# W gate and W up split by block of columns: 512, 512 and 352 instead of 384, 512 and 480

## The chip, the cores and the metric

The kernel runs on one core of one Trainium2 chip. The metric is the device time of one execution in microseconds (us); three runs of the kernel before gave 1096.69, 1098.86 and 1099.15. Engines are called PE (TensorE, the matrix engine; PEld is its weight load), DVE (VectorE), ACT (ScalarE), POOL (GpSimd) and SP (SyncE).

## The reference, cut to what matters

The input x has 128 sequences of 32 tokens of 512 numbers, so 4,096 tokens, in fp32. Two residual layers follow each other; the change lies in the second.

```python
# layer 0: base product, a router that picks 2 of 8 experts, low-rank experts
x = x + x @ W.T + 2.0 * lora(x, gates)            # D = 512, E = 8, rank 16

# layer 1: a gated MLP, F = 1376, each product with a low-rank term of the sequence's own adapter (1 of 16)
gate = x @ W_gate.T + 0.5 * (x @ A_gate.T) @ B_gate.T     # 512 -> 1376
up   = x @ W_up.T   + 0.5 * (x @ A_up.T)   @ B_up.T       # 512 -> 1376
act  = silu(gate) * up
down = act @ W_down.T + 0.5 * (act @ A_down.T) @ B_down.T # 1376 -> 512
x = x + down
```

## The kernel before

**Numbers in two parts.** The result has to be close to fp32, and PE works here on the type fp32r. So each fp32 operand is kept as a pair of fp32r tiles: `_hi` is the rounded copy (a cast on ACT), `_lo` is what is left (a subtraction on DVE). A product of two such pairs is three matmuls, in the function `product` (L755): hi by hi (L759), hi by lo (L760) and lo by hi (L761).

**Layer 0** runs over 8 chunks of 512 tokens. Its streamed operand is x, with tokens as columns: each matmul streams one row of 512 columns of `x_hi` or `x_lo` per partition, and the stationary operand is a 128 x 128 piece of W0, A0, B0 or, in the router (L773, L774), of `wr_both`. The result goes to DRAM as `x1_scratch`. While this layer runs, the weights of layer 1 come in piece by piece (`PIECES`): POOL loads a piece to a staging tile, ACT makes the hi part, DVE the lo part. W gate and W up stay in SBUF in `wg_hi` and `wg_lo`; the low-rank tables are too large for that, and are written back to DRAM, split, for gathers later.

**Layer 1** runs over 32 tiles of 128 tokens (`slots`: four written out, 28 in a loop of two tiles a turn, four written out for the ends). Here the tokens are the stationary operand, and the weights are streamed. The PE program of slot i, in this order, is

- `low_rank(i)`: 8 matmuls of 256 columns (L824), the tokens by the A tables of the four adapters of the tile;
- `down(i - 2)`: 66 matmuls of 288 columns (L849), the down product of the tile of two slots before;
- for each block fb = 0, 1, 2 of the 1,376 columns, `wide(i, s, fb, 0)` for gate and `wide(i, s, fb, 1)` for up. One call of `wide` is 4 chunks k of 128 inputs, each a `product` of three matmuls, and then two matmuls with `b_sb` (L839, L840) for the low-rank term: 14 matmuls, all as wide as the block. Six calls make 84 matmuls;
- `low_rank_out(i - 2)`: 4 matmuls (L857, L858), after the up call of block 0.

That makes 162 matmuls in a tile, each with a weight load of 128 x 128.

**Where the weights lie.** `wg_hi` has for each of the 4 chunks k one row of 2 x 1376 columns: gate of block 0, up of block 0, gate of block 1, and so on. The row is 11,008 bytes long, so the place of a streamed row relative to a multiple of 2,048 bytes differs from chunk to chunk. In the built program `wg_hi` starts at byte 16,512 of each partition and `wg_lo` at 60,544; the tokens `xs0_hi` start at 130,400, which is 1,376 past a multiple of 2,048. In layer 0 every streamed row of `x_hi` and `x_lo`, and `w0_hi` and `w0_lo` too, start 1,376 past a multiple of 2,048; `hg_hi`, `hg_lo` (streamed by the low-rank product of layer 0) and `wr_both` start 1,504 past one.

**What waits for what.** The first matmul with `b_sb` in a tile waits for `st`, the low-rank factors, that DVE makes from the result of `low_rank` (`t_lo_done`, L836). The gate call of a block waits until ACT has read the bank of two blocks before (`silu_done`), the up call until DVE has (`h1_done`). DVE's part for a block is `hidden` (L690): the product silu(gate) * up (L696) and the turning by 32 x 32 pieces into `y` (L701, and L705 for what is left when the block is no multiple of 128). In slot 0 alone ACT and DVE also split W down, in six pieces that come by DMA through two staging tiles (L507, L540); DVE does that between the `hidden` calls, and ahead of `turn_t(1)`, which makes the `st` of tile 1.

Block sizes and their first columns are set in one line (L27): `FO, FN = (0, 384, 896), (384, 512, 480)`.

Of the kernel before, what the change touches and what calls it, by code (L numbers as in the profile page):

```python
# [12 lines left out]
P = 128  # L13
# [4 lines left out]
F = 1376  # L18
NF = -(-F // P)
FP = NF * P  # L20
KD = D // P
# [2 lines left out]
SUB = N // P  # L24
NT = TOK // P
BPT = P // SEQ
FO, FN = (0, 384, 896), (384, 512, 480)  # L27
NB = len(FN)
DW = D + BPT * R1
DH = DW // 2  # L30
LANG_BIAS, SCALING, LORA_SCALE = 5.0, 2.0, 0.5


WGU_COLS = ((0, 1024), (1024, 1024), (2048, 2 * F - 2048))
OTHERS = ([("agu", h, 0) for h in range(2)] + [("adn", q, 0) for q in range(4)] + [("bdn", 0, 0)]
          + [("bgu", h, fb) for h in range(2) for fb in range(NB)])
N_WGU = KD * 3
# [18 lines left out]
def build(nc, xT, lang, adapter, w0, a0, b0, wr, wgu, wdn, agu, adn, bgu, bdn, out):  # L56
# [14 lines left out]
    def after(eng, semaphore, n):  # L71

        if not isinstance(n, int) or n > 0:
            eng.wait_ge(semaphore, n)

    with ExitStack() as ctx:
        def sb(name, shape, dt=F32, where=ctx):
            return where.enter_context(nc.sbuf_tensor(name, shape, dt))

        def pair(name, shape, where=ctx):  # L80

            return sb(name + "_hi", shape, F32R, where), sb(name + "_lo", shape, F32R, where)

        def sem(name):
            return ctx.enter_context(nc.semaphore(name))

        wg_hi, wg_lo = pair("wg", [P, KD, 2 * F])
        st = sb("st", [P, 2, 2, P], F32R)
        sd = sb("sd", [P, 2, P], F32R)
        t_diag = sb("t_diag", [P, 2, P])  # L90
# [18 lines left out]
        xs = [xs0, xs1]  # L109
# [72 lines left out]
        split_hi_done, split_lo_done = sem("split_hi_done"), sem("split_lo_done")  # L182
# [146 lines left out]
        def _(pool):  # L329
# [18 lines left out]
            def load_piece(n):  # L348
                kind, h, fb = PIECES[n]
                if kind == "wgu":  # L350
                    at, width = WGU_COLS[fb]
                    src = wgu[:, h, at:at + width]
                elif kind == "agu":
                    width, src = 1024, agu[:, 1024 * h:1024 * h + 1024]
                elif kind == "adn":
                    width = 4 * NF * R1
                    src = adn[:, width * h:width * h + width]
                elif kind == "bdn":
                    width, src = 1024, bdn
                else:  # L360
                    width = 2 * FN[fb]
                    src = bgu[h, :, 2 * FO[fb]:2 * FO[fb] + width]
                after(pool, split_lo_done, n + 1 - NSTAGE)
                pool.dma_start(stage[n % NSTAGE][:, 0:width], src).then_inc(stage_landed[n % NSTAGE], 16)

            pool.wait_ge(w0_landed, 16)
            for n in range(NP):
                load_piece(n)
# [42 lines left out]
        def _(act):  # L411
# [12 lines left out]
            for m in range(KD):  # L424
                cols = slice(m * P, (m + 1) * P)
# [4 lines left out]
            def split_hi(n):  # L430
                kind, h, fb = PIECES[n]
                src, dst = stage[n % NSTAGE], parts[n // 2 % 2]
                act.wait_ge(stage_landed[n % NSTAGE], 16 * (n // NSTAGE) + 16)
                if kind != "wgu":
                    after(act, parts_stored[n // 2 % 2], 16 * stored_before(n))
                if kind == "wgu":
                    at, width = WGU_COLS[fb]
                    ins = nc.scalar.copy(wg_hi[:, h, at:at + width], src[:, 0:width])
                elif kind == "agu":
                    ins = nc.scalar.copy(dst[:].rearrange("p (e two r) -> p e two r", two=2, r=2 * R1)[:, :, 0],  # L440
                                         src[:].rearrange("p (e r) -> p e r", r=2 * R1))
                elif kind == "adn":
                    ins = nc.scalar.copy(dst[:, 0:8 * NF * R1].rearrange("p (e two r) -> p e two r", two=2, r=R1)[:, :, 0],
                                         src[:, 0:4 * NF * R1].rearrange("p (e r) -> p e r", r=R1))
                else:
                    width = 1024 if kind == "bdn" else 2 * FN[fb]
                    ins = nc.scalar.copy(dst[:, 0:width], src[:, 0:width])
                ins.then_inc(split_hi_done, 1)
# [87 lines left out]
        def _(dve):  # L536
            G = 12

            def lo(out, x, hi, done):
                nc.vector.tensor_tensor(out, x, hi.bitcast(F32), ALU.subtract).then_inc(done, 1)  # L540
# [9 lines left out]
            for m in range(KD):  # L550
                dve.wait_ge(w0_hi_done, 3 + m)
                cols = slice(m * P, (m + 1) * P)
# [12 lines left out]
            def split_lo(n):  # L565
                kind, h, fb = PIECES[n]
                src, dst = stage[n % NSTAGE], parts[n // 2 % 2]
                dve.wait_ge(split_hi_done, n + 1)
                if kind == "wgu":
                    at, width = WGU_COLS[fb]  # L570
                    lo(wg_lo[:, h, at:at + width], src[:, 0:width], wg_hi[:, h, at:at + width], split_lo_done)
                elif kind == "agu":
                    both = dst[:].rearrange("p (e two r) -> p e two r", two=2, r=2 * R1)
                    lo(both[:, :, 1], src[:].rearrange("p (e r) -> p e r", r=2 * R1), both[:, :, 0], split_lo_done)
                elif kind == "adn":
                    both = dst[:, 0:8 * NF * R1].rearrange("p (e two r) -> p e two r", two=2, r=R1)
                    lo(both[:, :, 1], src[:, 0:4 * NF * R1].rearrange("p (e r) -> p e r", r=R1), both[:, :, 0], split_lo_done)
                else:
                    width = 1024 if kind == "bdn" else 2 * FN[fb]
                    lo(dst[:, 1024:1024 + width], src[:, 0:width], dst[:, 0:width], split_lo_done)  # L580
# [174 lines left out]
        def _(pe):  # L755
            def product(out, w, x, first, last):

                (wh, wl), (xh, xl) = w, x
                nc.tensor.matmul(out, wh, xh, start=first, stop=False, skip_group_check=True)  # L759
                nc.tensor.matmul(out, wh, xl, start=False, stop=False, skip_group_check=True)  # L760
                return nc.tensor.matmul(out, wl, xh, start=False, stop=last, skip_group_check=True)  # L761
# [65 lines left out]

            def wide(i, s, fb, g, summed):

                at = 2 * FO[fb] + g * FN[fb]  # L830
                cols = slice(at, at + FN[fb])
                bank = (gate_ps, up_ps)[g][(s + fb) % 2][:, 0:FN[fb]]
                for k in range(KD):
                    product(bank, (xs[s][0][:, k], xs[s][1][:, k]), (wg_hi[:, k, cols], wg_lo[:, k, cols]), k == 0, False)
                if fb == 0 and g == 0:
                    pe.wait_ge(t_lo_done, i + 1)  # L836
                if g == 0:
                    pe.wait_ge(b_landed[fb], 64 * i + 64)
                nc.tensor.matmul(bank, st[:, 0, g], b_sb[:, cols], start=False, stop=False, skip_group_check=True)  # L839
                nc.tensor.matmul(bank, st[:, 1, g], b_sb[:, cols], start=False, stop=True,  # L840
                                 skip_group_check=True).then_inc(summed, 1)
# [97 lines left out]
```

## Time and profile before

| | |
|---|---|
| runs of the kernel before | 1096.69, 1098.86, 1099.15 us (median 1098.86) |
| the profiled execution | 1096.37 us |
| its span, first to last instruction | 1094.8 us |
| PE busy | 1053.8 us, 96% of the span, 5,888 matmuls |
| DVE, ACT, POOL busy | 497.3, 222.8, 146.5 us |
| mean granted clock of PE | 0.985 |

A row of the timeline gives the start, the duration, the engine and line, and what it writes and reads. PE is pipelined: a matmul of 512 columns is shown with 0.39 us, but the next one starts 0.23 us after it. What a matmul costs in a full stream is the distance from its start to the start of the next, and this is what is meant by its pitch below.

### The profile page before, as it was taken

The numbers are of one execution on the slowest core, as the hardware profiler recorded it, in microseconds if no ns is written. First come the engines' busy times: TensorE is split into PE (matmuls) and PEld (weight loads), VectorE is DVE, ScalarE is ACT, GpSimd is POOL, SyncE is SP. The second block draws the span as 40 slices with busy tenths as digits, with TensorE's granted clock in tenths as the row PEclk, the third lists the DMA queues.
The fourth block names the chain that finished last, engine by engine and source line by source line (L and its number), as shares of the span: only waits on it lengthen the run. The fifth ranks groups of instructions, "written<-read, shape, count | busy, mean of one in ns | idle before, by whom it ended". The sixth has DMA issues, their size and how long they took to land.

```text
span 1094.8 us, 18764 instructions
## 1 busy us (share of the span) xinstructions
PE 1053.8 (96%) x5888; PEld 951.1 (87%) x5888; DVE 497.3 (45%) x1128; ACT 222.8 (20%) x296; POOL 146.5 (13%) x265
## 2 busy tenths in 40 slices
PE   7999999699999999999999999999999999999994
PEld 5777787599999999999999999999999999999984
DVE  5676664544444444444444444444444444444331
ACT  4343321311111111111211111111111111111110
POOL 2010000101111111111111111111111111111111
PEclk9999999899999999999999999999999999999997
DMA  8778647766666666666666666666666666666541
GB/s 279 244 259 325 225 165 228 237 196 199 199 196 199 194 194 191 196 197 194 197 195 195 196 195 196 199 190 189 197 198 195 191 196 194 197 190 195 187 115 39
DMA packets 115359, 217.86 MB, mean 199 GB/s; under 512 B 19841, under 2 KB 73090, under 8 KB 114946
## 3 DMA queue, kind: packets, MB, share of 16 engines
q1 hardware_dynamic: 77682, 126.31, 39.0%
q10 hardware_dynamic: 23040, 46.15, 14.1%
q0 software_dynamic: 14608, 45.04, 12.8%
q8 instruction: 16, 0.26, 0.1%
q14 instruction: 13, 0.11, 0.0%
HBM read 157.52 MB, written 59.90 MB: 199 GB/s over the span
## 4 chain that ended last, share of the span: by engine, by line
PE 90%; DMA 5%; DVE 2%; ACT 1%; issue 1%; SPq 0%; POOL 0%; DVEq 0%; ACTq 0%
PE acc L849 25%; PE rot L759 8%; PE rot L760 7%; PE rot L761 7%; PE acc L759 6%; PE acc L760 6%; PE acc L761 6%; PE aux L759 4%; PE aux L761 3%; PE aux L760 3%; PE rot L824 3%; DMA stage<-wgu 2%; PE rot L839 2%; PE rot L840 2%; PE aux L839 1%
## 5 line engine op out<-in xcount | busy, mean ns | idle before, releaser
L849 PE MATMUL acc<-wd,z_hi 128*128 128x288 f32 x1386 | 244.3, 297 | 2.5 <-DVE z_lo L540 2.5
L849 PEld LDWEIGHTS acc<-wd,z_hi 128*128 128x128 f32 x1386 | 205.5, 189 | 2.7 <-issue 2.6
L849 PE MATMUL acc<-wd,z_lo 128*128 128x288 f32 x693 | 149.6, 296 | 0.0
L759 PE MATMUL rot<-wg_hi,xs_hi 128*128 128x384 f32 (+2 forms) x384 | 142.6, 371 | 1.4 <-ACT s_sb L483 1.4
L760 PE MATMUL rot<-wg_lo,xs_hi 128*128 128x384 f32 (+2 forms) x384 | 141.9, 370 | 0.0
L761 PE MATMUL rot<-wg_hi,xs_lo 128*128 128x384 f32 (+2 forms) x384 | 141.8, 369 | 0.0
L849 PEld LDWEIGHTS acc<-wd,z_lo 128*128 128x128 f32 x693 | 112.6, 189 | 0.0
L696 DVE TENSOR_TENSOR s_sb<-s_sb,acc 128x512 f32<-128x512 f32 (+2 forms) x48 | 30.3, 631 | 171.6 <-PE acc L840 171.6
L696 DVE TENSOR_TENSOR s_sb<-s_sb,rot 128x384 f32<-128x384 f32 (+2 forms) x48 | 30.3, 632 | 168.1 <-PE rot L840 167.5
L386 POOL DMA_DIRECT2D res<-xt_scratch x128 | 70.6, 553 | 91.3 <-DMA out<-res 86.4
L376 POOL DMA_DIRECT2D xt_scratch<-yx x32 | 18.0, 561 | 482.7 <-DVE yx L587 482.7
L454 ACT CAST xs_hi<-xt_in 128x512 fp32r<-128x512 f32 x31 | 19.2, 621 | 310.9 <-issue 294.7
L759 PEld LDWEIGHTS rot<-wg_hi,xs_hi 128*128 128x128 f32 x384 | 72.0, 188 | 10.9 <-ACT s_sb L483 1.9
L761 PEld LDWEIGHTS rot<-wg_hi,xs_lo 128*128 128x128 f32 x384 | 72.0, 188 | 9.8
L760 PEld LDWEIGHTS rot<-wg_lo,xs_hi 128*128 128x128 f32 x384 | 72.1, 188 | 8.8
L540 DVE TENSOR_TENSOR xs_lo<-xt_in,xs_hi 128x512 fp32r<-128x512 f32 x32 | 22.2, 692 | 121.6 <-ACT xs_hi L454 121.6
L760 PE MATMUL acc<-wg_lo,xs_hi 128*128 128x512 f32 (+2 forms) x192 | 71.7, 373 | 0.0
L759 PE MATMUL acc<-wg_hi,xs_hi 128*128 128x512 f32 (+2 forms) x192 | 71.7, 373 | 0.0
L761 PE MATMUL acc<-wg_hi,xs_lo 128*128 128x512 f32 (+2 forms) x192 | 71.4, 372 | 0.0
L759 PE MATMUL aux<-wg_hi,xs_hi 128*128 128x512 f32 (+2 forms) x192 | 71.4, 372 | 0.0
L761 PE MATMUL aux<-wg_hi,xs_lo 128*128 128x512 f32 (+2 forms) x192 | 70.8, 369 | 0.0
L760 PE MATMUL aux<-wg_lo,xs_hi 128*128 128x512 f32 (+2 forms) x192 | 70.8, 369 | 0.0
(150 smaller groups left out, 1720.9 us busy)
## 6 DMA issues: line engine op xcount, KB each, us to landing
adn_sb<-adn_scratch SPq DMA_DIRECT2D x128, 176.0 KB, 3.8
act_scratch<-y ACTq DMA_DIRECT2D x32, 704.0 KB, 3.9
z<-act_scratch ACTq DMA_DIRECT2D x128, 176.0 KB, 4.3
a_sb<-a_scratch SPq DMA_DIRECT2D x128, 128.0 KB, 4.6
b_sb<-b_scratch SPq DMA_DIRECT2D x128, 128.0 KB, 3.0
b_sb<-b_scratch SPq DMA_DIRECT2D x128, 120.0 KB, 2.4
b_sb<-b_scratch SPq DMA_DIRECT2D x128, 96.0 KB, 2.2
x_scratch<-y_out SPq DMA_DIRECT2D x8, 1024.0 KB, 5.2
```

Source lines behind the costliest of these rows:

```text
L376: pool.dma_start(xt_dram[bass.ds(i, 1)].rearrange("i p c -> (i p) c"), yx[:]).then_inc(yx_stored, 16)
L386: pool.dma_start(res[SEQ * j:SEQ * j + SEQ], turned[j]).then_inc(res_landed, 16)
L454: nc.scalar.copy(xs[s][0][:], xt_in[:]).then_inc(xs_hi_done, 1)
L540: nc.vector.tensor_tensor(out, x, hi.bitcast(F32), ALU.subtract).then_inc(done, 1)
L696: nc.vector.tensor_tensor(h1, h1, up_ps[par][:, 0:FN[fb]], ALU.mult).then_inc(h1_done, 1)
L759: nc.tensor.matmul(out, wh, xh, start=first, stop=False, skip_group_check=True)
L760: nc.tensor.matmul(out, wh, xl, start=False, stop=False, skip_group_check=True)
L761: return nc.tensor.matmul(out, wl, xh, start=False, stop=last, skip_group_check=True)
L824: mm = nc.tensor.matmul(t_ps, xs[s][part][:, k], ranks, start=(k == 0 and part == 0), stop=(k == KD - 1 and part == 1), skip_group_check=True)
L839: nc.tensor.matmul(bank, st[:, 0, g], b_sb[:, cols], start=False, stop=False, skip_group_check=True)
L840: nc.tensor.matmul(bank, st[:, 1, g], b_sb[:, cols], start=False, stop=True, skip_group_check=True).then_inc(summed, 1)
L849: mm = nc.tensor.matmul(banks[h], part[:, f], wd[:, w, h * DH:(h + 1) * DH], start=(f == 0 and part is z_hi and w == 0), stop=False, skip_ ...
```

## The change

The blocks become 512, 512 and 352 columns wide, and `wg_hi`, `wg_lo` become three pairs of tiles, one for each block. In a pair of 512 a chunk's row is 4,096 bytes (gate 2,048, up 2,048). A tile of 480 numbers, `lead`, that nothing reads or writes stands ahead of them. In the built program the tiles `wg0_hi`, `wg0_lo`, `wg1_hi`, `wg1_lo` then start at bytes 18,432, 34,816, 51,200 and 67,584, all multiples of 2,048, and so does every streamed row of 2,048 bytes in them. `wg2_hi` starts at 83,968 (a multiple of 2,048) and `wg2_lo` at 95,232 (1,024 past one); its rows are 2,816 bytes a chunk, 1,408 of them gate. Every tile behind them moves up by 1,920 bytes: `st` from 104,576 to 106,496, `b_sb` from 115,296 to 117,216, `xs0_hi` from 130,400 to 132,320, `wd` from 140,640 to 142,560.

```diff
-FO, FN = (0, 384, 896), (384, 512, 480)
+FO, FN = (0, 512, 1024), (512, 512, 352)
...
-WGU_COLS = ((0, 1024), (1024, 1024), (2048, 2 * F - 2048))
...
-        wg_hi, wg_lo = pair("wg", [P, KD, 2 * F])
+        lead = sb("lead", [P, 480])
+        wg = [pair(f"wg{fb}", [P, KD, 2 * FN[fb]]) for fb in range(NB)]
...
                 if kind == "wgu":
-                    at, width = WGU_COLS[fb]
-                    src = wgu[:, h, at:at + width]
+                    width = 2 * FN[fb]
+                    src = wgu[:, h, 2 * FO[fb]:2 * FO[fb] + width]
...
-                    at, width = WGU_COLS[fb]
-                    ins = nc.scalar.copy(wg_hi[:, h, at:at + width], src[:, 0:width])
+                    ins = nc.scalar.copy(wg[fb][0][:, h], src[:, 0:2 * FN[fb]])
...
-                    at, width = WGU_COLS[fb]
-                    lo(wg_lo[:, h, at:at + width], src[:, 0:width], wg_hi[:, h, at:at + width], split_lo_done)
+                    lo(wg[fb][1][:, h], src[:, 0:2 * FN[fb]], wg[fb][0][:, h], split_lo_done)
...
-                at = 2 * FO[fb] + g * FN[fb]
-                cols = slice(at, at + FN[fb])
+                own_cols = slice(g * FN[fb], (g + 1) * FN[fb])
+                cols = slice(2 * FO[fb] + g * FN[fb], 2 * FO[fb] + (g + 1) * FN[fb])
                 bank = (gate_ps, up_ps)[g][(s + fb) % 2][:, 0:FN[fb]]
                 for k in range(KD):
-                    product(bank, (xs[s][0][:, k], xs[s][1][:, k]), (wg_hi[:, k, cols], wg_lo[:, k, cols]), k == 0, False)
+                    product(bank, (xs[s][0][:, k], xs[s][1][:, k]), (wg[fb][0][:, k, own_cols], wg[fb][1][:, k, own_cols]), k == 0, False)
```

No instruction changes its place on any engine; widths change. DVE's program for slot 0 shows it (`s_sb` holds silu(gate), `y` the turned result, `wd` the split W down). Before:

```order
184 L540 TENSOR_TENSOR xs_lo<-xt_in,xs_hi 128x512
185 L587 STREAM_TRANSPOSE yx<-xt_in 128x4x4x32
186 L696 TENSOR_TENSOR s_sb<-s_sb,rot 128x384
187 L701 STREAM_TRANSPOSE y<-s_sb 128x3x4x32
188 L540 TENSOR_TENSOR wd<-wd_stage,wd 128x2x512 x2
189 L696 TENSOR_TENSOR s_sb<-s_sb,acc 128x512
190 L701 STREAM_TRANSPOSE y<-s_sb 128x4x4x32
```

and in the changed kernel:

```order
184 L539 TENSOR_TENSOR xs_lo<-xt_in,xs_hi 128x512
185 L585 STREAM_TRANSPOSE yx<-xt_in 128x4x4x32
186 L694 TENSOR_TENSOR s_sb<-s_sb,rot 128x512
187 L699 STREAM_TRANSPOSE y<-s_sb 128x4x4x32
188 L539 TENSOR_TENSOR wd<-wd_stage,wd 128x2x512 x2
189 L694 TENSOR_TENSOR s_sb<-s_sb,acc 128x512
190 L699 STREAM_TRANSPOSE y<-s_sb 128x4x4x32
```

The first `hidden` of slot 0, ahead of the first two pieces of W down, grows from 384 to 512 columns.

PE's program at the end of the first gate call of tile 1, the tile whose `st` comes late (the semaphores named are those waited for). Before:

```order
774 L759 MATMUL aux<-wg_hi,xs_hi 128x384
775 L760 MATMUL aux<-wg_lo,xs_hi 128x384
776 L761 MATMUL aux<-wg_hi,xs_lo 128x384
777 L839 MATMUL aux<-b_sb,st 128x384 [waits b_landed0,t_lo_done]
778 L840 MATMUL aux<-b_sb,st 128x384
779 L759 MATMUL acc<-wg_hi,xs_hi 128x384 [waits h1_done]
780 L760 MATMUL acc<-wg_lo,xs_hi 128x384
```

and in the changed kernel:

```order
774 L757 MATMUL aux<-wg_hi,xs_hi 128x512
775 L758 MATMUL aux<-wg_lo,xs_hi 128x512
776 L759 MATMUL aux<-wg_hi,xs_lo 128x512
777 L837 MATMUL aux<-b_sb,st 128x512 [waits b_landed0,t_lo_done]
778 L838 MATMUL aux<-b_sb,st 128x512
779 L757 MATMUL acc<-wg_hi,xs_hi 128x512 [waits h1_done]
780 L758 MATMUL acc<-wg_lo,xs_hi 128x512
```

The wait stands at the same place, behind 12 matmuls of 512 columns instead of 384.

## Rows read from the trace of the kernel before

**Rows 1.** The page: busy time of the engines, and the granted clock in 40 slices.

```profile
PE 1053.8 (96%) x5888; PEld 951.1 (87%) x5888; DVE 497.3 (45%) x1128; ACT 222.8 (20%) x296; POOL 146.5 (13%) x265
...
PEclk9999999899999999999999999999999999999997
```

**Rows 2.** Waits of PE, longest in total: what, total us, times, longest.

```profile
PE aux L839 <- DVE st L540: 8.9, 1, 8.9
...
PE rot L759 <- ACT s_sb L483: 1.4, 1, 1.4
```

**Rows 3.** Busy us (instructions) of PE, PEld, DVE, ACT, POOL; clock; DMA share; GB/s.

```profile
200.00:215.00 15.00, 6.91 (x27) 6.45 (x28) 8.52 (x18) 2.67 (x4) 0.92 (x2) 0.66 0.87 260
260.00:1040.00 780.00, 780.00 (x4567) 721.67 (x4567) 333.55 (x790) 136.69 (x168) 113.57 (x195) 1.00 0.67 195
```

**Rows 4.** Timeline of PE, one tile: start us, duration us, engine, line, operation, shapes.

```profile
585.36 0.28 PE L824 MATMUL rot<-a_sb,xs_hi 128*128 128x256 f32 x1
...
586.31 0.30 PE L849 MATMUL acc<-wd,z_hi 128*128 128x288 f32 x1
...
595.11 0.33 PE L759 MATMUL aux<-wg_hi,xs_hi 128*128 128x384 f32 x1
...
597.53 0.34 PE L759 MATMUL acc<-wg_hi,xs_hi 128*128 128x384 f32 x1
...
599.99 0.30 PE L857 MATMUL acc<-bd_sb,sd 128*128 128x288 f32 x1
...
600.47 0.40 PE L759 MATMUL rot<-wg_hi,xs_hi 128*128 128x512 f32 x1
...
603.72 0.39 PE L759 MATMUL rot<-wg_hi,xs_hi 128*128 128x512 f32 x1
...
606.97 0.38 PE L759 MATMUL aux<-wg_hi,xs_hi 128*128 128x480 f32 x1
...
610.01 0.38 PE L759 MATMUL acc<-wg_hi,xs_hi 128*128 128x480 f32 x1
...
613.06 0.28 PE L824 MATMUL rot<-a_sb,xs_hi 128*128 128x256 f32 x1
```

**Rows 5.** Timeline of PE in layer 0, chunk 4, base product.

```profile
98.04 0.40 PE L759 MATMUL acc<-x_hi,w_hi 128*128 128x512 f32 x1
...
99.88 0.39 PE L761 MATMUL acc<-x_hi,w_lo 128*128 128x512 f32 x1
...
106.00 0.39 PE L761 MATMUL acc<-x_hi,w_lo 128*128 128x512 f32 x1
```

**Rows 6.** Timeline of PE in layer 0, chunk 6: low-rank product, then the router.

```profile
153.18 0.39 PE L759 MATMUL acc<-hg_hi,b_hi 128*128 128x512 f32 x1
...
155.28 0.40 PE L773 MATMUL rot<-x_hi,wr_both 128*128 128x512 f32 x1
```

**Rows 7.** Chain that ended last, 160 to 215 us: start us, us, what.

```profile
189.30 0.04 ACT s_sb L483
...
200.42 3.50 DMA wd_stage<-wdn
...
208.09 0.69 PE aux L839
```

**Rows 8.** Groups of ACT and DVE, shapes apart: busy us, mean ns, idle before.

```profile
L483 ACT ACTIVATE s_sb<-rot 128x512 f32<-128x512 f32 x16 | 9.5, 593 | 8.5 <-PE rot L840 8.5
...
L483 ACT ACTIVATE s_sb<-rot 128x384 f32<-128x384 f32 x16 | 7.8, 490 | 62.3 <-PE rot L840 62.3
...
L701 DVE STREAM_TRANSPOSE y<-s_sb 128x384 f32<-128x384 f32 x64 | 37.0, 578 | 3.4
...
L701 DVE STREAM_TRANSPOSE y<-s_sb 128x512 f32<-128x512 f32 x32 | 22.8, 711 | 1.1
...
L696 DVE TENSOR_TENSOR s_sb<-s_sb,rot 128x512 f32<-128x512 f32 x16 | 11.0, 688 | 55.3 <-PE rot L840 55.3
...
L696 DVE TENSOR_TENSOR s_sb<-s_sb,rot 128x384 f32<-128x384 f32 x16 | 8.9, 554 | 42.9 <-PE rot L840 42.3 <-issue 0.5
```

## The prediction

> **What bounds the kernel now.** I read the page's busy times first: PE is busy in 96% of the span, and its granted clock is at 9 tenths or more in nearly all slices [rows 1]. DVE at 45% and ACT at 20% have room. The table by stretch then shows that in the 780 us from 260 to 1040 PE is busy without a gap, at a clock of 1.00 [rows 3]. Of PE's waits the longest is 8.9 us, once, for DVE's `st` [rows 2]; it is the one of tile 1. So what counts is the time that 162 matmuls take in a row, and how that wait shifts.
>
> A tile lasts 613.06 - 585.36 = 27.70 us [rows 4]. Its parts, from start to start: down 8.80 us for 66 matmuls of 288 columns, so a pitch of 133.3 ns; block 0 (384 columns) 2.42 us for gate and 2.46 for up, 14 matmuls each, so 174.3 ns; block 1 (512) 3.25 and 3.25, so 232.1 ns; block 2 (480) 3.04 and 3.05, so 217.5 ns. At 2.4 GHz, the level of a clock of 1.00, these widths stream in 120, 160, 213.3 and 200 ns. So each matmul costs 13.3, 14.3, 18.8 and 17.5 ns more than its columns: some 11% to 8%. That part alone can change, since the columns of a tile stay the same (1,376 for gate, 1,376 for up, 14 times), and so does the count of matmuls.
>
> **The change part by part.**
>
> *New widths.* Blocks 0 and 1 both become 512 wide. From block 1 of before they take 4 x 3.25 = 13.00 us. A width of 352 is not in the trace; between 288 (133.3) and 384 (174.3) a straight line gives 133.3 + 64 x 0.427 = 160.6 ns, so 28 matmuls take 4.50 us. New sum of the wide calls 17.50 us; before 4.88 + 6.50 + 6.09 = 17.47. That is +0.03 us a tile. Tile 0 doesn't count, since a wait swallows it (below), so 31 tiles: +0.9 us. Read to 10 ns a row, this may be anything from 0 to +1.5; I take +0.6.
>
> *The place of the rows.* This is what the trace can only bound. From below: nothing streams faster than its columns, so 56 matmuls of 512 could lose at most 18.8 ns each, 1.05 us a tile, 33 us in all. From above: the slowest steady stretch of 512 columns in the trace is the low-rank product of layer 0, 2.10 us for 9, or 233.3 ns [rows 6], +1.2 ns on 56 matmuls, 0.07 us a tile, 2.1 us in all. In between stands the base product of layer 0: its first 8 matmuls take 1.84 us, 230 ns each, and the next 27 take 6.12 us, 226.7 ns [rows 5]. There all streamed rows lie at the same distance from a multiple of 2,048 bytes, as they will in the new blocks, but that distance is 1,376 and not 0.
>
> I take no gain, for three reasons. First, in block 2 of before the gate rows start at odd multiples of 128 bytes, and the up rows at multiples of 256 (16,512 + 9,088 = 25,600 for the first hi row, 60,544 + 9,088 = 69,632 = 34 x 2,048 for the first lo row), and both take the same, 3.04 and 3.05 us [rows 4]. Second, the gate and up rows of block 0 lie at the same four distances from a multiple of 1,024 in another order, and yet differ by 40 ns, while those of block 1 take the same 3.25: the place alone doesn't set the pitch. Third, within layer 0 the steady pitch of 512 columns is 226.7 where streamed row and stationary tile lie at the same distance from a multiple of 256 (1,376 and 1,376), and 233.3 where they are 128 bytes apart (1,504 and 1,376) [rows 5, 6]. In the wide calls that distance is 32 bytes, and it stays 32: (16,512 - 130,400) and (18,432 - 132,320) are both -113,888, as everything behind the blocks moves up with them. If it is the relation of the two reads that counts, nothing changes for any product, those of layer 0, down and the low-rank ones included: each of their pairs moves by 1,920 together. Cost taken: 0.
>
> The Trainium skill (TensorE: Matmul & The Clock Gate, "Back-to-back issue gap") puts the gap of isolated warm matmuls at N / 2.4 + 2.5 ns, so at 215.8 ns for 512 columns. The trace disagrees in size: no row of 512 columns is below 226.7 [rows 5]. By that rule, with its fixed part for each matmul, new widths change nothing; if aligned rows were to reach it, the sum would be 56 x 16.3 ns x 31 = 28 us less, an estimate from that page.
>
> *The wait in tile 1.* PE stands 8.9 us at the low-rank matmul of gate block 0 in tile 1 [rows 2], until 208.09. The chain into it is silu of block 0 of tile 0 (189.30), its product and turning on DVE, the pieces of W down by DMA, the last landing after 200.42, then `st` [rows 7]. It hangs on DVE, ACT and DMA, not on PE's pace. On it block 0 grows: silu 593 - 490 = 0.10 us, the product 688 - 554 = 0.13, the turning 711 - 578 = 0.13 [rows 8]: the end of the wait moves by +0.36 us. SP's loads of W down that wait for DVE's pieces move with it. What PE has done by then grows by 12 x (232.1 - 174.3) = 0.69 us, which goes from behind the wait into it. Net -0.3 us. Tile 0 itself is covered: its longer block 0 (28 x 58 ns = 1.6 us) falls into the 1.4 us that PE waits there for silu before block 2 [rows 2], and its shorter block 2 (28 x 57 ns = 1.6 us) brings PE to the long wait sooner. So that wait should read about 8.9 + 0.36 + 1.6 - 0.7 = 10.2 us, and still cost nothing more; without the cover of the silu wait tile 0 would be as long as before, to 0.1 us. The half-speed stretch around the wait (clock 0.66 from 200 to 215 [rows 3]) follows the idle time and stays.
>
> *The rest.* The split of W gate and W up still moves 1,024, 1,024 and 704 columns a chunk; the pieces of the B tables change from 768, 1,024, 960 to 1,024, 1,024, 704, the same sum, beside layer 0's matmuls. The `hidden` of block 2 gets shorter and that of block 0 longer, under PE's 27.7 us a tile. The wait of `low_rank_out` for `sd` gets 28 matmuls of 512 as cover, not of 384; in the loop PE never stands there now [rows 3], so that is worth nothing. All 0.
>
> *Sum.* +0.6 - 0.3 = +0.3 us on the profiled execution's 1096.37 us, so 1096.7. That execution was 2.5 us below the median of 1098.86; on the median I predict 1099.1.
>
> **The rivals.**
>
> *A, the new rows lock in (faster).* Rows at one and the same place reach layer 0's pace. For it: its 226.7 ns, with just this regularity, and that the wide calls of before, whose rows move from chunk to chunk, don't reach it. Against it: the three reasons above. If each run of 14 goes as in rows 5 (8 at 230, 4 at 226.7, 2 at 232), it gains 8 x 2.1 + 4 x 5.4 = 38 ns, four times a tile, 31 tiles: 4.8 us. If all 56 run at 226.7: 56 x 5.4 x 31 = 9.4 us. I put it at 6 us, 1093.
>
> *B, the wide rows pay more (slower).* One mechanism: what a matmul costs above its columns depends on how the streamed read falls against the weight load beside it, and aligned rows fall badly on each one. Then 512 columns take the 233.3 ns of rows 6 (+0.07 us a tile), and the 352 the 17.5 ns above its columns that 480 has, 164.2 ns instead of 160.6 (+0.10 us a tile). Together 0.17 x 31 = 5.3 us: 1104. It decides from +1.3 ns on each of the 84 matmuls (3.4 us), or 0.8 ns (2.2 us) if it is to be seen. For it: 13.3 to 18.8 ns grows with the width. Against: the 384 beside it stays near the 288, and the aligned rows of block 2 aren't slower.
>
> *C, aligned rows reach nearly the bare columns (much faster).* 10 to 28 us off, 1088 and below. Only the gap between 226.7 and 213.3 speaks for it; no stretch of the trace is there.
>
> **How the numbers follow.** The forecast (no change) 0.41, A 0.32, B 0.22, C 0.05. A measurement of this kernel can't tell less than about 0.2%, 2.2 us, from no change. Faster by more: C, most of A (0.30) and 0.04 of the forecast's own spread, 0.39. Slower: 0.19 of B and 0.04 of the forecast, 0.23. Within: 0.38. The likeliest case alone would be 1096.9 to 1101.3; with A and B the range is 1090.5 to 1103.5.
>
> **What the profile after would show.** Starts of block 0 and of block 1 each 3.25 us apart for a call; the 352 calls 2.25 us; down still 8.80 us; a tile 27.7 us; the wait at the first low-rank matmul of tile 1 near 10 us, ending some 0.3 us later. The forecast is wrong if calls of 512 columns take 3.20 us or less (A), 3.27 and the 352 ones 2.30 or more (B), or if the pitch of down or of layer 0 changes, whose rows only move as a whole.

## The result, and the profile after

The changed kernel takes 1098.4 us (median of 22 runs, 1095.87 to 1100.9), the kernel before 1096.05 on the same chip (22 runs, 1093.47 to 1099.15). The ratio is 1.0021, with a 95% interval of 1.0013 to 1.0030: it is slower, by some 2.3 us, and whether by more than the 0.2% of the prediction the interval doesn't settle. The forecast was no change, with +0.3 us as its sum. The profiled execution has a span of 1097.3 us, against 1094.8.

The page of the changed kernel gives the busy time of the engines and the granted clock in 40 slices.

```profile
PE 1055.4 (96%) x5888; PEld 938.4 (86%) x5888; DVE 495.9 (45%) x1128; ACT 223.5 (20%) x296; POOL 146.5 (13%) x265
...
PEclk9999999799999999999999999999999999999997
```

PE is busy 1.6 us longer than in [rows 1]; DVE (495.9 against 497.3) and ACT (223.5 against 222.8) do nearly what they did. The clock dips in the same slices, in the eighth to 7 tenths and not 8.

The timeline of PE shows one tile of the loop, at the same place as in [rows 4]: start, duration, engine and line, what is written and read.

```profile
586.78 0.28 PE L822 MATMUL rot<-a_sb,xs_hi 128*128 128x256 f32 x1
...
587.74 0.70 PE L847 MATMUL acc<-wd,z_hi 128*128 128x288 f32 x4
...
596.53 0.39 PE L757 MATMUL aux<-wg_hi,xs_hi 128*128 128x512 f32 x1
...
599.79 0.39 PE L757 MATMUL acc<-wg_hi,xs_hi 128*128 128x512 f32 x1
...
603.04 0.29 PE L855 MATMUL acc<-bd_sb,sd 128*128 128x288 f32 x1
...
603.52 0.40 PE L757 MATMUL rot<-wg_hi,xs_hi 128*128 128x512 f32 x1
...
606.78 0.39 PE L757 MATMUL rot<-wg_hi,xs_hi 128*128 128x512 f32 x1
...
610.03 0.32 PE L757 MATMUL aux<-wg_hi,xs_hi 128*128 128x352 f32 x1
...
612.27 0.32 PE L757 MATMUL acc<-wg_hi,xs_hi 128*128 128x352 f32 x1
...
614.52 0.28 PE L822 MATMUL rot<-a_sb,xs_hi 128*128 128x256 f32 x1
```

From start to start: down 8.79 us, block 0 3.26 and 3.25, block 1 3.26 and 3.25, block 2 2.24 and 2.25, and the whole tile 614.52 - 586.78 = 27.74, where [rows 4] had 27.70. Averaged over the tiles of the loop, each of which lasts as long as the last to 1 ns, the trace has 27,706.6 ns before and 27,740.0 after: +33.4 ns a tile. (The loop holds 26 of the 34 slots, slots 4 to 29, in 13 turns, and not 28.) The tiles from slot 2 to slot 31 all have this length, so over these 30 it is 1.0 us.

The waits of PE (what, total us, times, longest) read

```profile
PE aux L837 <- DVE st L539: 9.8, 1, 9.8
PE acc L757 <- DVE hg_lo L539: 5.6, 4, 2.4
...
PE rot L757 <- ACT s_sb L482: 0.5, 1, 0.5
```

The long wait of tile 1 is 9.8 us where [rows 2] had 8.9, the silu wait 0.5 where it had 1.4. The second row is new among the costs: it is in layer 0, and the trace of before has 4.7 us in 3 waits for it. By stretch:

```profile
200.00:215.00 15.00, 6.39 (x16) 5.02 (x17) 7.85 (x16) 2.90 (x5) 0.93 (x2) 0.54 0.89 260
260.00:1040.00 780.00, 780.00 (x4563) 709.87 (x4562) 330.95 (x784) 137.43 (x168) 113.59 (x195) 1.00 0.69 195
```

The loop is as full as in [rows 3], but from 200 to 215 the clock averages 0.54 and not 0.66.

Followed by milestones, the 2.5 us between the two spans come together like this:

| stretch | before | after | difference |
|---|---|---|---|
| start to chunk 5 of layer 0 | 118.37 | 118.00 | -0.4 |
| chunk 5 to chunk 6 | 19.39 | 20.28 | +0.9 |
| chunk 6 to tile 0 | 36.91 | 36.91 | 0.0 |
| tile 0 to tile 2, with the long wait | 50.50 | 50.97 | +0.5 |
| slots 2 to 31 | 831.20 | 832.20 | +1.0 |
| the last two slots and the end | 38.47 | 38.95 | +0.5 |

Two of these rows come back in other executions, as the experiments show: the +1.0 of the tiles in every one, and the +0.9 in layer 0 in seven of the eight in which the pieces are cut and ordered like this. The first, the fourth and the last go up and down between executions.

**What happens in chunk 5.** Three timelines, of PE, ACT and DVE, of the kernel before (for ACT and DVE the brackets give the idle time before, and what ended it):

```profile
118.37 0.40 PE L759 MATMUL rot<-x_hi,a_hi 128*128 128x512 f32 x1
...
137.76 0.40 PE L759 MATMUL rot<-x_hi,a_hi 128*128 128x512 f32 x1
...
127.85 0.78 ACT L438 CAST wg_hi<-stage 128x704 fp32r<-128x704 f32 x1 [3.12 <-DMA stage<-wgu]
...
130.52 0.69 DVE L637 TENSOR_TENSOR hg_sb<-h_sb,rot 128x512 f32<-128x512 f32 x1 [0.97 <-PE rot L801]
131.90 0.69 DVE L540 TENSOR_TENSOR hg_lo<-hg_sb,hg_hi 128x512 fp32r<-128x512 f32 x1 [0.69 <-ACT hg_hi L467]
```

and of the changed kernel:

```profile
118.00 0.40 PE L757 MATMUL rot<-x_hi,a_hi 128*128 128x512 f32 x1
...
138.28 0.40 PE L757 MATMUL rot<-x_hi,a_hi 128*128 128x512 f32 x1
...
129.79 0.78 ACT L437 CAST wg_hi<-stage 128x704 fp32r<-128x704 f32 x1 [5.03 <-DMA stage<-wgu]
...
131.41 0.68 DVE L635 TENSOR_TENSOR hg_sb<-h_sb,rot 128x512 f32<-128x512 f32 x1
132.77 0.69 DVE L539 TENSOR_TENSOR hg_lo<-hg_sb,hg_hi 128x512 fp32r<-128x512 f32 x1 [0.69 <-ACT hg_hi L466]
```

Counted from the first matmul of the chunk (118.37 and 118.00), ACT takes the 704-column piece of W up and gate 9.48 us later before, 11.79 after, and ends its idle time on the DMA both times. DVE works in order: the lo part of that piece stands ahead of `hg_sb`, the gated low-rank hidden values. Before, `hg_sb` starts at 12.15 and is held by PE alone (0.97 <- PE rot L801); after, it starts at 13.41, straight behind the piece. `hg_lo` follows at 13.53 and 14.77, PE's low-rank product needs it, and the chunk is 0.9 us longer. The DMA issues of the same stretch (KB each, median us to landing), before and after:

```profile
b_scratch<-parts SPq DMA_DIRECT2D x1, 1024.0 KB, 5.6
b_scratch<-parts SPq DMA_DIRECT2D x1, 768.0 KB, 9.6
...
stage<-wgu POOLq DMA_DIRECT2D x1, 352.0 KB, 6.7
```

```profile
b_scratch<-parts SPq DMA_DIRECT2D x2, 1024.0 KB, 8.5
...
stage<-wgu POOLq DMA_DIRECT2D x1, 352.0 KB, 8.5
```

The piece of the B table that goes out beside it is 1,024 KB in place of 768, POOL issues the load of the 704 columns 3.27 us into the chunk and not 2.80, and the load takes 8.5 us and not 6.7.

### The profile page after: what moved, and what is told of

The parts are those of the page before. It is cut to its first block, busy times and chain, and to the rows that moved or that the text cites. A ratio compares the mean times of both kernels' runs of the same rounds, so it can differ in the third digit from the quotient of the medians.

```text
span 1097.3 us, 18636 instructions
## 1 busy us (share of the span) xinstructions
PE 1055.4 (96%) x5888; PEld 938.4 (86%) x5888; DVE 495.9 (45%) x1128; ACT 223.5 (20%) x296; POOL 146.5 (13%) x265
## 4 chain that ended last, share of the span: by engine, by line
PE 87%; DMA 7%; DVE 3%; ACT 1%; issue 1%; SPq 0%; POOL 0%; DVEq 0%; ACTq 0%
PE acc L847 25%; PE rot L757 7%; PE rot L758 7%; PE rot L759 7%; PE acc L757 5%; PE acc L758 5%; PE acc L759 5%; DMA stage<-wgu 4%; PE aux L758 3%; PE aux L759 3%; PE aux L757 3%; PE rot L822 3%; PE rot L837 2%; PE rot L838 2%; PE aux L837 1%
## 5 line engine op out<-in xcount | busy, mean ns | idle before, releaser
L757 PE MATMUL rot<-wg_hi,xs_hi 128*128 128x512 f32 (+1 forms) x384 | 142.4, 371 | 0.5 <-ACT s_sb L482 0.5
L758 PE MATMUL rot<-wg_lo,xs_hi 128*128 128x512 f32 (+1 forms) x384 | 142.1, 370 | 0.0
L759 PE MATMUL rot<-wg_hi,xs_lo 128*128 128x512 f32 (+1 forms) x384 | 142.0, 370 | 0.0
L694 DVE TENSOR_TENSOR s_sb<-s_sb,acc 128x512 f32<-128x512 f32 (+1 forms) x48 | 30.3, 631 | 168.9 <-PE acc L838 168.9
L757 PE MATMUL acc<-wg_hi,xs_hi 128*128 128x512 f32 (+1 forms) x192 | 72.1, 375 | 0.0
L758 PE MATMUL acc<-wg_lo,xs_hi 128*128 128x512 f32 (+1 forms) x192 | 71.9, 374 | 0.0
L759 PE MATMUL acc<-wg_hi,xs_lo 128*128 128x512 f32 (+1 forms) x192 | 71.8, 374 | 0.0
L758 PE MATMUL aux<-wg_lo,xs_hi 128*128 128x512 f32 (+1 forms) x192 | 71.2, 371 | 0.0
L757 PE MATMUL aux<-wg_hi,xs_hi 128*128 128x512 f32 (+1 forms) x192 | 71.2, 371 | 0.0
L759 PE MATMUL aux<-wg_hi,xs_lo 128*128 128x512 f32 (+1 forms) x192 | 71.1, 370 | 0.0
```

The source lines that it names most:

```text
L694: nc.vector.tensor_tensor(h1, h1, up_ps[par][:, 0:FN[fb]], ALU.mult).then_inc(h1_done, 1)
```

## The experiments

The theories ahead of the runs: the place of rows relative to multiples of 2,048 does nothing; what sets a matmul's cost above its columns is the distance of the streamed row from the stationary tile, taken modulo 256 bytes (32 in both kernels); and the rest of the slowdown is the B table's piece. The rival is that the rows' own place, or the widths as such, make the pitch. In the numbers below a call is 14 matmuls, each figure a mean over the loop's tiles. The distances of the table are those of five of the six calls. The up rows of block 2 lie another 128 bytes on in every kernel here, since the gate row ahead of them is 480 or 352 columns long, 1,920 or 1,408 bytes, and both are odd multiples of 128: where the table has 32 they are at 160, and where it has 0 they are at 128. The texts on record ahead of the runs leave this out.

| run | distance of rows and tokens mod 256 | tile, ns | time, us | ratio, 95% interval |
|---|---|---|---|---|
| kernel before | 32 | 27,706.6 | 1095.3 to 1096.1 | 1 |
| changed kernel | 32 | 27,740.0 | 1098.4 | 1.0021 [1.0013, 1.0030] |
| e1 no lead | 32 | 27,740.0 | 1098.11 | 1.0015 [1.0003, 1.0028] |
| e4 old widths | 32 | 27,706.6 | 1095.64 | 0.9993 [0.9979, 1.0007] |
| e7 order of the B pieces | 32 | 27,740.0 | 1097.04 | 1.0011 [0.9994, 1.0028] |
| e2 gap 32 behind W | 0 | 27,593.3 | 1092.88 | 0.9974 [0.9959, 0.9988] |
| e5 the same in the kernel before | 0 | 27,593.3 | 1091.32 | 0.9966 [0.9950, 0.9982] |
| e3 gap 160 behind W, single run | 128 | 27,780.0 | 1097.21 | |
| e12 gap 96 behind `sd`, single run | 192 | 27,779.9 | 1097.99 | |
| e6 gap 32 behind `sd` | 0, `b_sb` and `st` too | 27,446.6 | 1087.1 | 0.9913 [0.9879, 0.9946] |
| e10 the same again | 0, `b_sb` and `st` too | 27,446.6 | 1087.84 | 0.9924 [0.9905, 0.9943] |
| e11 gap 288 behind `sd`, single run | 0, `b_sb` and `st` too | 27,446.6 | 1089.18 | |
| e8 gap 32 behind `sd` in the kernel before | 0, `b_sb` and `st` too | 27,493.3 | 1088.95 | 0.9937 [0.9914, 0.9960] |
| e9 gap 32 behind `sd`, and the order | 0, `b_sb` and `st` too | 27,446.6 | 1085.69 | 0.9901 [0.9884, 0.9919] |

Single runs stand without an interval; what they show is in their traces. The kernel before took 1099.03 in the one run beside e11 and e12.

**e1_no_lead: is it the multiples of 2,048?**

```diff
-        lead = sb("lead", [P, 480])
```

> The changed kernel without the tile `lead`: all tiles from wg0_hi on start 1,920 bytes lower, so no row of W gate and W up starts at a multiple of 2,048 bytes any more (wg0_hi at 16,512, 128 past one). Every pair of reads keeps its distance. Theory 1 (only the distance of the streamed row from the stationary tile, modulo 256 bytes, and the widths count): a tile of the loop stays at 27.74 us, calls of 512 columns at 3.25 to 3.26, of 352 at 2.245; time as the changed kernel, 1098.4. Theory 2 (the place at a multiple of 2,048 counts): the calls of 512 move away from 3.25 us, by 0.04 or more, and the tile with them.

Without `lead` every tile lies 1,920 bytes lower, and no streamed row is at a multiple of 2,048. The tile takes 27,740.0 ns, and each of its calls is as long as in the changed kernel. The place of the rows by itself does nothing.

**e4_old_widths: is it the widths?**

```diff
-FO, FN = (0, 512, 1024), (512, 512, 352)
+FO, FN = (0, 384, 896), (384, 512, 480)
```

> The changed kernel with the old blocks of 384, 512 and 480 columns, still in three pairs of tiles behind `lead`, so that the rows of the 512 block lie at multiples of 2,048 bytes. Distance of streamed rows and xs 32 modulo 256, as before. Theory 1 (distance and widths): a tile of 27.71 us within 0.02, calls of 512 at 3.25; the step of layer 0 from chunk 5 to chunk 6 at 19.39 us as before; the time of the kernel before, within 0.15%. Theory 2 (multiples of 2,048 count): calls of 512 differ from 3.25 us.

The start of one tile and of the next in this run's timeline of PE:

```profile
584.43 0.28 PE L822 MATMUL rot<-a_sb,xs_hi 128*128 128x256 f32 x1
...
612.14 0.28 PE L822 MATMUL rot<-a_sb,xs_hi 128*128 128x256 f32 x1
```

27.71 us, and the mean is that of the kernel before to 0.1 ns. A pair of tiles for each block, `lead`, and the place of everything behind the blocks are kept. The widths go back, and so does the time: 2.8 us below the changed kernel (between medians, 1.7 to 4.1 by resampling the runs), or 2.1 us if each is first set against the kernel before that ran beside it. All of the slowdown comes with the widths, directly or by the pieces that are cut after them.

**e7_b_order: the B table's pieces.**

```diff
-          + [("bgu", h, fb) for h in range(2) for fb in range(NB)])
+          + [("bgu", h, fb) for h, order in ((0, (0, 1, 2)), (1, (2, 0, 1))) for fb in order])
```

> The changed kernel with the last three pieces of the B tables in the order 704, 1024, 1024 columns instead of 1024, 1024, 704, so that no piece of chunk 5 is wider than before (704 and 1,024 where the kernel before has 768 and 1,024). Theory (the wider piece, split on ACT and DVE and stored in 1,024 KB, delays the landing of the W piece behind it, and with it `hg` of chunk 5): the step from chunk 5 to chunk 6 goes back from 20.28 to 19.39 us, the kernel 0.5 to 0.9 us faster than the changed one. Rival (an accident of single executions): the step stays at 20.28 in about three of four executions. A tile of the loop stays at 27.74 us.

The second half of the B table now starts with its 704 columns, so that the small store comes in chunk 5 again. Chunk 5 in this run's timelines of PE, ACT and DVE:

```profile
115.79 0.40 PE L757 MATMUL rot<-x_hi,a_hi 128*128 128x512 f32 x1
...
135.18 0.40 PE L757 MATMUL rot<-x_hi,a_hi 128*128 128x512 f32 x1
...
125.97 0.78 ACT L437 CAST wg_hi<-stage 128x704 fp32r<-128x704 f32 x1 [3.87 <-DMA stage<-wgu]
...
127.94 0.69 DVE L635 TENSOR_TENSOR hg_sb<-h_sb,rot 128x512 f32<-128x512 f32 x1 [0.27 <-PE rot L799]
129.32 0.69 DVE L539 TENSOR_TENSOR hg_lo<-hg_sb,hg_hi 128x512 fp32r<-128x512 f32 x1 [0.69 <-ACT hg_hi L466]
```

From 115.79 on, ACT has the piece at 10.18, `hg_sb` waits for PE alone again (0.27 <- PE rot L799) and starts at 12.15, and the chunk lasts 19.39 us, as before. Over all profiled runs the split is this: where the small piece is in that place (the kernel before, e5, e8, e7, e9), POOL issues the load 2.68 to 2.80 us into the chunk, it takes 6.5 to 7.5 us, `hg_lo` starts at 13.5, and the chunk lasts 19.39 every time. e4, 768 KB too, has 19.53; there the load beside it is of 960 columns and not 704, since this kernel cuts W by its widths, and takes 7.7 us. Where the large one is there (the changed kernel, e1, e2, e3, e6, e10, e11, e12), the load is issued at 3.27 or 3.28 and takes 7.5 to 8.9 us, and the chunk lasts 20.27 to 20.66 in seven of eight. The eighth is e3, where the load took the 7.5 us, about a microsecond less than in the others, and the chunk lasted 19.41. So the larger store comes with half a microsecond on the issue and with a longer load, how much longer varies, and it is the two together that make PE wait. In the time e7 is 1.4 us below the changed kernel (resampled: from 3.2 below to 0.1 above), or 0.7 if each is first set against the kernel before beside it: in line with 0.9 and not a proof by itself.

**e2_gap32 and e5_before_gap32: distance 0 between W and the tokens.** Into the changed kernel, between the tiles of W and `st`; and likewise behind the pair `wg` of the kernel before:

```diff
+        gap = sb("gap", [P, 8])
```

> The changed kernel with an unused tile of 32 bytes between wg2_lo and st: W gate and W up stay at multiples of 2,048 bytes, everything behind them moves up by 32, so that the distance from xs to the streamed rows becomes 0 modulo 256 (it was 32). No other pair of reads changes its distance. Theory 1: the wide matmuls of 512 columns go to layer 0's steady 226.7 ns, with 352 already there: a call of 512 from 3.25 to between 3.17 (all at 226.7) and 3.22 us (eight of each twelve still settling), a tile from 27.74 to between 27.42 and 27.60, the kernel to 1088 to 1094 us. Theory 2: nothing moves, 27.74 us a tile, since the rows still start at multiples of 2,048.

> The kernel before (blocks of 384, 512, 480 in wg_hi and wg_lo, rows at all places) with an unused tile of 32 bytes behind wg_lo: distance 0 modulo 256. Theory 1: the calls of 512 drop from 3.25 to 3.17 to 3.22 us, those of 480 from 3.05 towards 2.99, up of 384 from 2.46 to 2.43; a tile from 27.71 to 27.4 to 27.6 us, the kernel 3 to 9 us faster, though no row is at a multiple of 2,048. Theory 2 (it takes rows at a multiple of 2,048): 27.71 us as before.

A tile of e2 in the timeline of PE, calls of block 0, then of block 2, then the next tile:

```profile
590.65 0.40 PE L758 MATMUL aux<-wg_hi,xs_hi 128*128 128x512 f32 x1
...
593.86 0.40 PE L758 MATMUL acc<-wg_hi,xs_hi 128*128 128x512 f32 x1
...
604.00 0.32 PE L758 MATMUL aux<-wg_hi,xs_hi 128*128 128x352 f32 x1
...
606.27 0.32 PE L758 MATMUL acc<-wg_hi,xs_hi 128*128 128x352 f32 x1
...
608.49 0.28 PE L823 MATMUL rot<-a_sb,xs_hi 128*128 128x256 f32 x1
```

A call of 512 columns is at 3.21 and 3.23 us where it was at 3.26 and 3.25; block 2 gains next to nothing (2.27 and 2.22 where it had 2.24 and 2.25). Nothing but 32 unused bytes was added. e5 does the same in the old layout, whose rows lie at many places: its calls of 512 columns go from 3,253 and 3,247 to 3,211 and 3,227 ns, those of 384 don't gain (2,439 and 2,449, before 2,422 and 2,458), and the tile falls to the same 27,593.3 ns. The largest gain of one call is that of the up call of block 2, 480 columns, from 3,053 to 3,006 ns, and its rows are now at 128 and not at 0; the gate call beside it, at 0, goes from 3,044 to 3,041 alone.

**e3_gap160: is it distance 0, or any other than 32?**

```diff
+        gap = sb("gap", [P, 40])
```

> The same with an unused tile of 160 bytes: the distance becomes 128 modulo 256, as in the low-rank product and the router of layer 0. Theory 1: calls of 512 columns at 233.3 ns a matmul, 3.26 to 3.27 us, a tile of 27.74 to 27.80 us. Theory 2: 27.74 us as in the changed kernel. A third possibility, that any distance other than 32 helps: like the kernel with 32 bytes.

At 128 bytes the calls of 512 columns take 3,247 to 3,257 ns, as at 32; one call of block 2 gets longer (2,312 ns), and the tile takes 27,780.0 ns, with e12 the longest of all. Distance 128 buys nothing for 512 columns. The run also settles a rival: the tokens start 128 bytes past a multiple of 256 here, and in e5 too, but W starts at a multiple of 256 here and 128 past one there. e5 gains and e3 doesn't, so it isn't the place of the tokens that counts for these calls, but how the two lie to each other.

**e6_gap_after_sd and e8_before_gap_after_sd: the low-rank pair at 0 too.** The gap moves behind `sd`, so that the tokens stand at 0 to W, and `b_sb` at 0 to `st` as well (for the up call of block 2 both at 128):

```diff
         sd = sb("sd", [P, 2, P], F32R)
+        gap = sb("gap", [P, 8])
```

> The changed kernel with the unused 32 bytes behind sd instead of ahead of st: now the streamed W rows, the streamed B rows, xs and st all start at multiples of 256 bytes, so that the two matmuls with b_sb don't break the pattern of a call. Theory 1: all 14 matmuls of a call at some 16 cycles of 1.2 GHz above their columns: calls of 512 at 3.17 to 3.19 us, of 352 at 2.24, a tile at 27.41 to 27.50 us (27.59 with the gap ahead of st), the kernel 2 to 5 us faster than that one, 1087 to 1091. If the first matmuls of a call settle anew whatever stands before them: 27.59, the same as with the gap ahead of st.

> The kernel before, with the unused 32 bytes behind sd: streamed W and B rows, xs and st all start 128 bytes past a multiple of 256; no row at a multiple of 2,048 but by chance. Theory 1: as with the new widths, every call near 16 cycles a matmul above its columns: calls of 384 at 2.43 us, of 512 at 3.17 to 3.19, of 480 at 2.99 to 3.02, a tile at 27.40 to 27.50 us, the kernel 1086 to 1091 us. Theory 2 (rows at multiples of 2,048 needed): 27.59 or more.

Calls of 512 columns fall to 3,173 to 3,203 ns in e6. From the fifth matmul of a call at the latest (in the up calls from the first) each stands 226.7 ns after the last one, which is 13.3 ns over its 213.3 ns of columns, the same 13.3 that down pays on average on its 288. In e8, 480 columns come down from 3,044 and 3,053 to 3,034 and 2,983. Gate and up of block 2, then the next tile, in its timeline of PE:

```profile
602.31 0.38 PE L760 MATMUL aux<-wg_hi,xs_hi 128*128 128x480 f32 x1
...
605.35 0.37 PE L760 MATMUL acc<-wg_hi,xs_hi 128*128 128x480 f32 x1
...
608.33 0.28 PE L825 MATMUL rot<-a_sb,xs_hi 128*128 128x256 f32 x1
```

The gate call, at distance 0, takes 3.04 us, and its matmuls stay 16.7 ns above their columns on average; the up call, at 128, takes 2.98 us, and all but its first stand 213.3 ns apart, 13.3 above. So what 0 does for 512 columns, 128 does for 480: the good distance isn't the same for every width. The old widths give 27,493.3 ns, the new 27,446.6: with the gap behind `sd` the new widths are the shorter ones, by 47 ns a tile; without it they were the longer ones, by 33.

**e11_gap288 and e12_gap96: which remainder?** In e6, the gap of 8 numbers becomes 72 and 24:

```diff
-        gap = sb("gap", [P, 8])
+        gap = sb("gap", [P, 72])
```

> A gap of 288 bytes behind sd in place of 32: all distances between streamed rows and stationary tiles move by 256 bytes against the run with the gap of 32, so they stay 0 in steps of 256. If only the remainder by 256 counts, the tile stays at 27.45 us with calls of 512 columns at 3.17 to 3.20 us. If a remainder by 512 or more counts, or the closeness of particular tiles, the calls change, to 3.25 us or to something new.

> A gap of 96 bytes behind sd: the distance between the wide rows and the tokens becomes 64 bytes past a multiple of 256 (192 seen from the other side). Seen so far: 0 gives 226.7 ns for 512 columns, 32 and 128 give 232 to 233. If 0 is the one good remainder, the calls of 512 columns stay near 3.25 us and the tile at 27.7 to 27.8. If the remainder by 64 counts and not by 256 (128 speaks against it), they take 3.17 to 3.20.

Start of one tile and of the next in e11, timeline of PE:

```profile
582.71 0.28 PE L823 MATMUL rot<-a_sb,xs_hi 128*128 128x256 f32 x1
...
610.15 0.28 PE L823 MATMUL rot<-a_sb,xs_hi 128*128 128x256 f32 x1
```

27.44 us again, and the mean of every call within 0.3 ns of e6: a shift by 256 bytes changes nothing. In e12, distance 192, the gate and up calls of block 0 start at

```profile
595.77 0.39 PE L758 MATMUL aux<-wg_hi,xs_hi 128*128 128x512 f32 x1
...
599.04 0.39 PE L758 MATMUL acc<-wg_hi,xs_hi 128*128 128x512 f32 x1
```

so the first takes 3.27 us, and the tile 27,779.9 ns. Of the remainders tried (0, 32, 128, 192), 0 is the one good one for 512 columns. The runs of e11 and e12 differ by 8.8 us, and tiles alone give 31 x 0.333 = 10.3.

**e9_gap_and_order and e10_gap_again: a version that beats both kernels.** e9 is e6 with the edit of e7; e10 is e6 once more beside it.

> The changed kernel with two edits: a gap of 32 bytes behind sd (wg rows, b_sb, st and xs all at the same distance from a multiple of 256), and the pieces of the second half of the B table in the order 2, 0, 1. If the two effects are apart from each other, a tile stays at 27.45 us and the step from chunk 5 to chunk 6 of layer 0 goes from 20.3 back to 19.4 us, so some 0.9 us less than with the gap alone: 1086 to 1087 us, ratio 0.990 to 0.992 to the kernel before. If the shifted step in layer 0 was only an accident of one execution, the time is that of the gap alone.

> The gap behind sd alone, beside the run with both edits. Theory: 1087 to 1088 us, tile 27.45 us, step from chunk 5 to 6 at 20.3 us or above; the difference to the run with both edits is 0.9 us if the order of the B pieces adds its own term, 0 if it doesn't.

A tile of e9 in the timeline of PE, to be held against the one above, row by row:

```profile
580.19 0.28 PE L823 MATMUL rot<-a_sb,xs_hi 128*128 128x256 f32 x1
...
589.94 0.40 PE L758 MATMUL aux<-wg_hi,xs_hi 128*128 128x512 f32 x1
...
593.14 0.39 PE L758 MATMUL acc<-wg_hi,xs_hi 128*128 128x512 f32 x1
...
596.31 0.29 PE L856 MATMUL acc<-bd_sb,sd 128*128 128x288 f32 x1
...
596.79 0.41 PE L758 MATMUL rot<-wg_hi,xs_hi 128*128 128x512 f32 x1
...
599.99 0.39 PE L758 MATMUL rot<-wg_hi,xs_hi 128*128 128x512 f32 x1
...
603.17 0.32 PE L758 MATMUL aux<-wg_hi,xs_hi 128*128 128x352 f32 x1
...
605.42 0.32 PE L758 MATMUL acc<-wg_hi,xs_hi 128*128 128x352 f32 x1
...
607.63 0.28 PE L823 MATMUL rot<-a_sb,xs_hi 128*128 128x256 f32 x1
```

Calls of 512 columns: 3.20, 3.17, 3.20, 3.18; of 352: 2.25, 2.21; the tile 607.63 - 580.19 = 27.44 us. Chunk 5 lasts 19.39 us in e9, 20.49 in e10. e9 takes 1085.69 us, 0.9901 of the kernel before [0.9884, 0.9919]; e10 1087.84. The difference is 2.2 us, by resampling 0.3 to 4.1, so there is a gain, and 0.9 lies within; the trace accounts for 1.1 in chunk 5. Against the changed kernel e9 is 1.2% faster.

## Why the prediction was right and wrong

- **The place of the rows: cost 0.** Right, and for the third of its reasons: the distance of the two reads, and not the place of one. That reason says of all the wide calls that they are at 32; the up call of block 2 is at 160, but in both kernels, so what it concludes holds. Rival A (rows lock in) fell with e1 and with the 3.25 us of the calls. Its 226.7 ns is real, and layer 0 had hinted at why [rows 5, 6]; but for 512 columns it takes a distance of 0, and the change keeps 32. Rival B had the mechanism half: the cost above the columns does depend on how the two reads fall against each other, but aligned rows fall no worse than others, and the 352 columns pay 13.8 ns (4.493 us / 28 - 146.7) and not 17.5.
- **New widths: +0.03 us a tile.** Right: 4 calls of 512 at 13.01 us (predicted 13.00), two of 352 at 4.49 (4.50). The step after that was mis-sized: from 31 x 0.03 = +0.9 us I took +0.6, since the rows are read to 10 ns; it was +1.0 (30.0 of the 33.4 ns a tile are in the wide calls, the rest in the low-rank ones of 256 columns).
- **The rest, all 0: the pieces of the B tables, "the same sum, beside layer 0's matmuls".** This step failed. The sum is the same, the order isn't: in chunk 5 a store of 1,024 KB stands where 768 stood, the load of W beside it is issued 0.47 us later and lands later still, and DVE, in order, takes `hg_sb` late. That is +0.9 us on PE in the trace, gone again in those of e7 and e9. The prediction saw only the work of ACT and DVE on the pieces and not the queue behind them; in the trace of before the slack was there to read: 12.15 - 9.48 = 2.67 us between the piece on ACT and `hg_sb`, of which the chain through the piece (0.81 us from ACT's start to DVE's, 0.81 more until DVE is free for `hg_sb`) leaves about a microsecond, and the landing moved by 2.3.
- **The wait in tile 1: end 0.36 us later, cost -0.3.** The parts are there: the wait is 9.8 us (predicted 10.2), it ends 208.61 - 175.19 = 33.42 us after tile 0 starts, where before it was 208.09 - 174.67 = 33.42. So its end didn't move by 0.36. The silu wait of tile 0, which was to be filled, kept 0.5 of its 1.4 us. The -0.3 isn't to be seen: tile 0 to tile 2 took 0.5 us longer.
- **"The half-speed stretch follows the idle time and stays."** This failed in size: the granted clock is at its lower level from 201.3 to 211.6 us before, from 201.0 to 214.7 after. In one profiled execution each it lasts 13.7 us in four of the ten kernels with the new widths and 10.2 in the other six; with the old widths 10.2 three times and 6.8 once. So it changes between executions, and whether the longer block 0 makes the long one more likely stays open. Tile 0 to tile 2 takes 49.2 to 52.0 us in these ten and 50.0 to 51.4 in the four. Of the ten, the four with the long stretch average 51.3 us (50.4 to 52.0), the six others 50.1 (49.2 to 51.1): the stretch may cost about a microsecond, more than the -0.3 and than the +0.5 measured, so neither the -0.3 nor its opposite can be read from single traces.
- **Sum.** Predicted +0.3 us. The two terms that repeat give +1.0 + 0.9 = +1.9; measured are +2.35 between medians, 1.4 to 3.3 by the interval. The 0.4 left over isn't told apart from nothing. The predicted time came out near since the missed term is small, not since each step held.

The Trainium skill (SBUF — State Buffer, "A bandwidth-pool intuition that's wrong (but worth ruling out)") lists for TensorE's weight load a second, independent read port of SBUF beside the one of the moving operand. The runs here show that a stream with a weight load ahead of each matmul does depend on where the two lie to each other: for 512 columns 226.7 ns, once it has settled, at distance 0, and 232 to 234 on average over a call at 32, 128 and 192. That the two reads meet somewhere is an argument from this, and no run shows where.

## What to carry to other kernels

Where every matmul brings its own weight load, and the stream has no gaps, look at the byte distance between the streamed rows and the stationary tiles: here a multiple of 256 was worth some 5 ns on each matmul of 512 columns, and 32 bytes of unused memory took 0.29 us off a tile and 1.0% off the changed kernel (0.9924 of the kernel before, where it had 1.0021). Try it for each width, as 480 columns gained at 128. When widths change, follow what else is cut by the same numbers: a transfer beside the work that "adds up to the same" can still be the larger one at the one place where little slack is left. And when a term is worked out at +0.9, leave it at +0.9.

## What the runs showed of the hardware

- What a matmul pays above its columns isn't set by its width alone. For 512 columns at 2.4 GHz it settles at 13.3 ns (226.7 - 213.3) with distance 0, and is 18.6 to 20.8 on average over a call at 32, 128 and 192. The prediction had read it as growing with width, and at 32 it does: 14.3 for 384, 17.5 for 480, 18.8 for 512. In e8 it settles at 13.3 for 384 and for 512 alike.
- For 512 columns it depends on the distance modulo 256 bytes (gap 32 and gap 288 agree call by call to 0.3 ns), not on the place of the streamed row (1,920 bytes of shift change no call).
- For 480 columns 0 is not the good distance: 216.7 ns a matmul (3,034 / 14) at 0 in e8, 213.1 (2,983 / 14) at 128, and 217.4 and 218.1 at 32 and 160 before. Why it changes with the width no run shows. Calls of 384 gained 18 ns together at distance 0 (2,422 and 2,458 ns before, 2,435 and 2,427 in e8). Those of 352 take between 2,217 and 2,312 ns, and the shortest (e6, up) and the longest (e3, gate) both have their rows 128 from the tokens, so the distance modulo 256 alone doesn't set them. Down takes 8,798 ns in every run, and no run changed its distance: `wd` and `z_hi` both lie behind the gap.
- The pitch within a call isn't uniform but runs in short patterns that repeat (in the up calls of 512 columns of the changed kernel 233.3, 234.2, 230.8 and 235.0 ns in turn), and in the loop each tile repeats the last to 1 ns. So it is the mean over a call, and not the pitch of one matmul, that is to be compared between kernels.
